# Last attention chunk reduced before its deviation is known, and first roundings moved to VectorE

## The edit

In the last chunk each block's mean is subtracted first (`last_centred`), its row maximum is taken from the centred rows into `c_lm`, and the two maxima are multiplied by the two reciprocal deviations in one operation. ScalarE multiplies the centred rows by the reciprocal deviation in place (`norm_y_last`), before the turn. The last low part of the weights is computed by VectorE before the global maximum's matmul is waited for instead of after the scale. The first half of the first integer chunk is rounded by VectorE, the other by ScalarE. In the down stage's first chunk the first third is scaled, signed and rounded in one VectorE operation; the other two thirds stay as they were.

```diff
@@ ScalarE
+            def norm_y_last(t):
+                act.wait_ge(l_xc_rdy, 2 * t + 2)
+                act.wait_ge(l_rstd_rdy, t + 1)
+                act.activation(yb[:, L % 2, t, :], yb[:, L % 2, t, :], ACT.Copy, scale=rstd2[:, t:t + 1]).then_inc(l_y_rdy, 1)
+
             def turned_y_last():
+                norm_y_last(0)
+                norm_y_last(1)
                 for t in range(2):
                     act.wait_ge(l_yT_ps, t + 1)
...
-            for d in range(KD):
-                act.activation(xqi[:, 0, d], yT[:, d, 0:CH], ACT.Copy, scale=c_ix).then_inc(xqi0_rdy if d == 0 else xqi_rdy, 1)
+            act.activation(xqi[:, 0, 1], yT[:, 1, 0:CH], ACT.Copy, scale=c_ix).then_inc(xqi_rdy, 1)
...
-            for g in range(3):
+            for g in range(1, 3):
                 k = slice(2 * g, 2 * g + 2)
                 act.activation(oq[:, 0, k], hid[:, k, 0:CD], ACT.Copy, scale=c_co).then_inc(oq0_rdy if g < 2 else oqa_rdy, 1)
@@ VectorE
-                def last_norm(t):
-                    dve.wait_ge(l_rstd_rdy, t + 1)
+                def last_centred(t):
                     if t == 0:
                         dve.wait_ge(yT_ps, L - 1)
-                    dve.tensor_scalar(yb[:, L % 2, t, :], xa[:, 2 * L + t, :], mv2[:, t, 0:1], rstd2[:, t:t + 1],
-                                      ALU.subtract, ALU.mult).then_inc(l_y_rdy, 1)
-
-                def last_max(t):
-                    dve.wait_ge(l_y_rdy, t + 1)
-                    return dve.tensor_reduce(ymx[:, L + t:L + t + 1], yb[:, L % 2, t, :], AX.X, ALU.max, apply_absolute_value=True)
+                    dve.tensor_scalar(yb[:, L % 2, t, :], xa[:, 2 * L + t, :], mv2[:, t, 0:1], None, ALU.subtract).then_inc(l_xc_rdy, 1)
+                    dve.wait_ge(l_xc_rdy, 2 * t + 1)
+                    dve.tensor_reduce(c_lm[:, t:t + 1], yb[:, L % 2, t, :], AX.X, ALU.max,
+                                      apply_absolute_value=True).then_inc(l_xc_rdy, 1)
 
                 last_stats(0)
+                last_centred(0)
                 last_stats(1)
-                last_norm(0)
-                last_max(0)
-                last_norm(1)
-                last_max(1).then_inc(ym_done, 1)
+                last_centred(1)
+                dve.wait_ge(l_xc_rdy, 4)
+                dve.wait_ge(l_rstd_rdy, 2)
+                dve.tensor_tensor(ymx[:, L:L + 2], c_lm, rstd2, ALU.mult).then_inc(ym_done, 1)
...
             dve.tensor_scalar(diag[:], ident[:], c_loc[:, 0:1], None, ALU.mult).then_inc(ydiag_rdy, 1)
+            weight_part(8)
             dve.wait_ge(ym_ps, 1)
             link(dve.tensor_reduce(c_all[:, 0:1], m_bank[:, 0:P], AX.X, ALU.max))
             link(dve.tensor_scalar(c_sx, c_all[:, 0:1], 1.0 / QMAX, EPS, ALU.mult, ALU.max))
             dve.reciprocal(c_ix, c_sx).then_inc(scales, 1)
-            weight_part(8)
+            dve.wait_ge(scales, 1)
             dve.wait_ge(yT_rdy, N)
+            dve.tensor_scalar(xqi[:, 0, 0], yT[:, 0, 0:CH], c_ix, None, ALU.mult).then_inc(xqi0_rdy, 1)
             dve.tensor_scalar(c_kg, c_sx, c_dn[:, 0:1], None, ALU.mult).then_inc(half_free[0], 1)
...
                 for g in range(3):
                     k = slice(2 * g, 2 * g + 2)
                     n = g + 1 if g < 2 else 1
-                    dve.wait_ge(oq0_rdy if g < 2 else oqa_rdy, n)
                     done_ = oqs0_rdy if g < 2 else oqs_rdy
-                    dve.tensor_tensor(oq[:, 0, k], oq[:, 0, k], sg[:, k], ALU.mult).then_inc(done_, 1)
+                    if g == 0:
+                        dve.wait_ge(scales, 5)
+                        dve.scalar_tensor_tensor(oq[:, 0, k], hid[:, k, 0:CD], c_co, sg[:, k], ALU.mult, ALU.mult).then_inc(done_, 1)
+                    else:
+                        dve.wait_ge(oq0_rdy if g < 2 else oqa_rdy, 1)
+                        dve.tensor_tensor(oq[:, 0, k], oq[:, 0, k], sg[:, k], ALU.mult).then_inc(done_, 1)
                     dve.wait_ge(done_, n)
                     dve.tensor_copy(oh[:, 0, k], oq[:, 0, k]).then_inc(oh0_rdy if g < 2 else oh_rdy, 1)
```

More of the change, by code:

```diff
@@ L182, in build @@
     mv2 = col(4).rearrange("p (t s) -> p t s", s=2)
+    c_lm = col(2)
     vp2, rstd2, nm2, nmr2 = col(2), col(2), col(2), col(2)
@@ L247, in build @@
         ydiag_rdy, ym_ps = sem("ydiag_rdy"), sem("ym_ps")
-        l_f_ps, l_x1_rdy, l_bn_done, l_mv_done, l_vp_done, l_rstd_rdy, l_y_rdy, l_yT_ps = map(
-            sem, ("l_f_ps", "l_x1_rdy", "l_bn_done", "l_mv_done", "l_vp_done", "l_rstd_rdy", "l_y_rdy", "l_yT_ps"))
+        l_f_ps, l_xc_rdy, l_x1_rdy, l_bn_done, l_mv_done, l_vp_done, l_rstd_rdy, l_y_rdy, l_yT_ps = map(
+            sem, ("l_f_ps", "l_xc_rdy", "l_x1_rdy", "l_bn_done", "l_mv_done", "l_vp_done", "l_rstd_rdy", "l_y_rdy", "l_yT_ps"))
         loc_rdy, all_rdy, chain, scales = map(sem, ("loc_rdy", "all_rdy", "chain", "scales"))
```

## The program it belongs to

```python
def act_qdq(x):                       # ACT_BITS = 16
    qmax = 2.0 ** (ACT_BITS - 1) - 1.0
    scale = jnp.maximum(jnp.max(jnp.abs(x)) / qmax, 1e-12)     # one scale of the whole tensor
    return jnp.clip(jnp.round(x / scale), -qmax - 1.0, qmax) * scale

def _L0_ffn_ref(x, w_gate, w_up, w_down):
    x = act_qdq(x)
    up = act_qdq(x @ lpbq_dequant(w_up).T)
    gate = act_qdq(x @ lpbq_dequant(w_gate).T)
    sig = fixed_qdq_u16(jax.nn.sigmoid(gate))
    gate = act_qdq(gate * sig)
    o = act_qdq(gate * up)
    return o @ lpbq_dequant(w_down).T

# x: (4, 1024, 256); w_gate, w_up: (768, 256); w_down: (256, 768)
x = x + jnp.tanh(g_xattn[0]) * _L0_xattn_ref(_layernorm(x, axis=-1), ctx_1024, ...)
x = x + jnp.tanh(g_ffn[0]) * _L0_ffn_ref(_layernorm(x, axis=-1), w_gate, w_up, w_down)
```

## The kernel as it stood

| | us |
|---|---|
| median of three runs | 445.87 |
| lowest and highest | 445.47, 446.4 |
| the profiled execution's own time | 446.07 |
| its span | 444.2 |
| PE busy | 428.3 (96%) |
| DVE busy | 336.4 (76%) |
| ACT busy | 290.0 (65%) |
| POOL busy | 116.2 (26%) |

### One profiled run, no edit

How to read it: one execution, slowest core, us unless ns; L and a number is a source line. 1 busy time by engine, 2 the same in 40 slices (tenths; PEclk the granted TensorE clock), 3 DMA queues, 4 the chain that set the end, 5 groups by cost and what they waited for, 6 DMA issues and landing times.

```text
span 444.2 us, 6830 instructions
## 1 busy us (share of the span) xinstructions
PE 428.3 (96%) x2432; PEld 294.7 (66%) x2432; DVE 336.4 (76%) x637; ACT 290.0 (65%) x376; POOL 116.2 (26%) x124
## 2 busy tenths in 40 slices
PE   4799999999999989999999999999999999999997
PEld 3688889988988878444444444444444444888886
DVE  5876669676574676884446799999988888997784
ACT  2577468667646254663443899996587778987750
POOL 1248435576749551100000024333000000000000
PEclk9999999999999999999999999999999999999999
DMA  7950002000200200200000000000000000334442
GB/s 235 327 183 0 1 2 94 2 1 2 94 1 0 96 1 2 94 0 0 0 0 1 0 0 0 1 0 1 0 0 0 0 0 23 120 123 141 142 142 72
DMA packets 20673, 21.14 MB, mean 48 GB/s; under 512 B 825, under 2 KB 20392, under 8 KB 20648
## 3 DMA queue, kind: packets, MB, share of 16 engines
q1 hardware_dynamic: 20628, 20.82, 14.8%
q10 hardware_dynamic: 20, 0.00, 0.0%
HBM read 12.43 MB, written 8.39 MB: 47 GB/s over the span
## 4 chain that ended last, share of the span: by engine, by line
PE 60%; issue 18%; DVE 14%; ACT 6%; DMA 1%; POOL 0%; ACTq 0%; POOLq 0%; DVEq 0%
PE ps L785 12%; PE ps L750 9%; PE ps L566 5%; PE ps L755 5%; PE ps L578 5%; PE ps L584 5%; PE ps L580 5%; DVE cols L1456 4%; PE ps L547 3%; DVE hid L1472 2%; ACT hid L1024 2%; PE ps L556 2%; PE ps L623 1%; PE ps L533 1%; PE ps L615 1%
## 5 line engine op out<-in xcount | busy, mean ns | idle before, releaser
L750 PE MATMUL ps<-xh,wuh 128*128 128x512 f16 x192 | 72.8, 379 | 0.8 <-DVE gq L1495 0.8
L750 PE MATMUL ps<-xh,wul 128*128 128x512 f16 x192 | 72.8, 379 | 0.0
L755 PE MATMUL ps<-xl,wuh 128*128 128x512 f16 x192 | 57.1, 379 | 0.0
L1435 DVE TENSOR_REDUCE cols<-hid x10 | 22.9, 2286 | 24.3 <-ACT hid L1001 24.3
L785 PE MATMUL ps<-wdh,oh 128*128 128x256 f16 x168 | 37.4, 273 | 0.0
L785 PE MATMUL ps<-wdl,oh 128*128 128x256 f16 x168 | 37.4, 273 | 0.0
L484 POOL PARTITION_ALL_REDUCE cols<-cols x4 | 1.5, 365 | 135.0 <-DVE cols L1395 129.2
L1001 ACT ACTIVATE hid<-ps 128x2048 f32 x10 | 18.7, 1875 | 27.5 <-PE ps L755 27.5
L750 PE MATMUL ps<-xh,wgh 128*128 128x512 f16 x96 | 36.4, 379 | 0.0
L750 PE MATMUL ps<-xh,wgl 128*128 128x512 f16 x96 | 36.4, 379 | 0.0
L750 PEld LDWEIGHTS ps<-xh,wuh 128*128 (+1 forms) x192 | 18.8, 98 | 24.1 <-issue 1.8
(11 more groups left out here) (225 smaller groups left out, 1009.7 us busy)
## 6 DMA issues: line engine op xcount, KB each, us to landing
x_scratch<-xa SPq DMA_DIRECT2D x4, 1024.0 KB, 4.4
xo<-x_scratch SPq DMA_DIRECT2D x16, 256.0 KB, 2.7
out_dram<-xo SPq DMA_DIRECT2D x15, 256.0 KB, 2.2
xa<-in_x SPq DMA_DIRECT2D x3, 1024.0 KB, 12.1
xa<-in_x SPq DMA_DIRECT2D x4, 256.0 KB, 4.9
wv<-in_L_xattn_W_qv SPq DMA_DIRECT2D x1, 1024.0 KB, 8.9
wr<-in_L_ffn_w_gate SPq DMA_DIRECT2D x1, 768.0 KB, 10.1
wr<-in_L_ffn_w_up SPq DMA_DIRECT2D x1, 768.0 KB, 11.4
```

The lines of the kernel that those rows point to most:

```text
L750: pe.matmul(ps[hf][:, q, :], w_[:, d, ds(k * P, P)], xh[:, d, n], start=d == 0 and w_ is wh, stop=False)
L755: mm = pe.matmul(ps[hf][:, q, :], wh[:, d, ds(k * P, P)], xl[:, d, n], start=False, stop=d == KD - 1)
L1435: dve.tensor_reduce(gmx[:, ds(k * 2 + hf, 1)], unit(hid, k, hf), AX.X, ALU.max, apply_absolute_value=True).then_inc(gm_done, 1)
```

## A guess before measuring

TensorE was taken to bound the kernel on both sides of the two changed places. 445.87 - 0.5 (attention end and gate start) - 0.45 (down stage) = 444.9 us; predicted 445.0 us, range 444.4 to 445.7.

## Timing with the edit

Run time stayed within half a per cent, down by 0.3%.

| | before | after |
|---|---|---|
| median, us (7 runs each) | 446.29 | 444.95 |
| lowest and highest | 445.47, 446.8 | 443.88, 445.4 |
| ratio, 95% interval | | 0.997 (0.9957 to 0.9982) |
| span of the profiled execution | 444.2 | 443.1 |

What follows compares the result with a forecast made beforehand.

Steps and rivals of the forecast that it cites:

- The down stage: Start of down stage: one VectorE operation, estimated 0.7 us, replaces two-engine rounding and signing; first matmul 0.45 us sooner, kept.
- The new order of the last chunk: Attention end: diagonal ready about 0.65 us sooner, near 181.1; its matmul near 181.7 against 181.77, behind two warming matmuls.
- The way to the other side: Attention end: ScalarE's scaling holds the diagonal's matmul 0.4 us past today's, single operations run slowly; about 446.3 us; slower 0.07.
- The first columns of the gate: Gate start: VectorE rounds 512 columns in estimated 0.5 us, ScalarE the other half side by side; residue about 0.5 us sooner.
- The gate runs TensorE-bound from there, so 0.5 us is kept.: From the residue at the gate's start onward: TensorE bounds the gate, so the 0.5 us gained is kept.

## Looking back

### Why the prediction came out right, and where its steps were off

The change made the kernel 1.34 us faster by the medians (446.29 to 444.95, ratio 0.997, interval 0.9957 to 0.9982); the prediction had 445.0 us, with about equal chances for more and for less than 0.89 us saved. The main cause is that two hand-overs between engines, in which TensorE did nothing useful, became shorter: 0.72 us at the end of the attention and 0.40 us at the start of the down stage, together the 1.1 us by which the span fell (444.2 to 443.1). The prediction had 0.5 and 0.45. That it came within 0.05 us of the measured time is luck: it counted from 445.87 us, the median of three runs, where seven have 446.29, and its saving of 0.95 us was too small; the two errors cancel.

A gain here is the difference of two starts in the spans before and after. The common mark of all traces is the statistics of the last chunk's first block (177.13 us before, 177.11 after), which stand just ahead of everything that the change moves.

- **The down stage.** Foretold: one operation of about 0.7 us right behind the last scale, the first matmul 0.45 us sooner, kept to the end. Right in its mechanism; the operation took 0.75 us, and the gain was 0.40 us both in the changed kernel and with this part put into the kernel before alone. From the first down matmul to VectorE's last operation it took 63.09 us in both of these and in the kernel before, so the gain was kept.
- **The new order of the last chunk.** Foretold: the diagonal (by which the rows' maximum is made global) 0.65 us sooner, its matmul only 0.07, because it stands behind a late second turn of the normed rows and two warming matmuls. The queue was the right reason, the loss was overstated: the diagonal came 0.74 us sooner and its matmul 0.23. ScalarE scaled a block in 0.51 us, not 0.55, and began at 180.28, about 0.1 us sooner than the turn foretold near 181.0 implies. The reciprocal of the scale gained more than the matmul's start (0.33 us; 0.31 from the common mark), since the maximum over the matmul's output began 0.43 us behind its start instead of 0.52. With this part alone TensorE's second token chunk of the gate came 0.31 us sooner. That the two warming matmuls cost most of the rest was shown by leaving them out, with two of the ten later ones: the diagonal's matmul then followed 0.13 us behind its diagonal, and the reciprocal came another 0.41 us sooner. The way to the other side that the prediction named, this matmul 0.4 us later than before, did not come.
- **The first columns of the gate.** Foretold: the residue (the low part of the first rounded tokens) 0.5 us sooner, and TensorE with it. The residue came 0.94 us sooner, from the 0.33 above and from 0.62 of the split rounding and the moved weights (alone in the kernel before); VectorE rounded its half in 0.48 us where 0.5 was foretold. This is the step that failed: TensorE doesn't follow the residue here. It issued its first gate matmul right behind the ten warming matmuls, and its second token chunk gained 0.74 us (0.72 from the common mark). With eight of them in place of ten it gained 0.17 us more.
- **The weights.** The prediction gave the moved weights no price. In the changed kernel VectorE rounds right behind the reciprocal, where they stood: with them put back there 0.29 us of the gain were lost (one execution), and the split rounding without the move is worth 0.12 us beside the new order alone.
- **"The gate runs TensorE-bound from there, so 0.5 us is kept."** Through the gate this holds: from its second token chunk to the reciprocal of its scale it took 62.76 us in both kernels. Behind it, between the gate's scale and the up scale, the chain of waits runs mainly through ScalarE and VectorE, so that TensorE is not what keeps the gain there. The stretch starts from the gate's scale and took 65.46 us before and 65.48 after. That it took the same in these two is in part luck: in six variants of the kernel it took 65.51 to 65.66 us in five and 64.61 in the sixth. With the new order alone and with the rounding and the weights alone, 0.17 and 0.20 us of their gain at the gate were gone at the up scale in the profiled execution. In the kernel after the chain begins so, with ScalarE back to back (start us, us, engine, output, line):

```profile
248.43 2.01 ACT ag L1039
...
250.52 2.00 ACT hid L1032
252.52 1.90 ACT gq L1021
```

The sum was 0.95 us where the traces have 1.1: the attention end was 0.22 too small, the down stage 0.05 too large. What none of the runs can tell by time is each part alone: the ratios 0.9996 (new order), 0.999 (rounding and weights) and 0.9989 (down stage) have intervals that include 1; their product, 0.9975, lies beside the 0.997 of the whole. That the whole is faster is shown by time; how it divides rests on the traces, one execution each.

### What to carry to other kernels

When a chain of small operations before a stage is shortened, look next at what stands in the in-order queue of the engine that waits for it: filler that was free while the chain was long is then what it waits for; here taking four such matmuls out of the changed kernel brought the gate forward by another 0.58 us, beside the 1.1 us of the change. Count from a common operation just ahead of the first one that moves, not from the start of the span, and split a change into its parts by such distances when each is below what repeated timing can resolve; then follow them to the end of the kernel, since a later stretch can differ from trace to trace by as much as a part brings (here by 0.2 us, once by 0.85). An independent operation behind a result costs nothing only as long as the same engine has no part in the next step (0.29 us here); the same work in the wait ahead of the result was free.

### What the runs showed of the hardware

TensorE ran its matmuls in order even where a later one had its data: the diagonal's matmul started 0.56 us behind its diagonal with two warming matmuls ahead of it and 0.13 us without. The Trainium skill says so of matmuls in "TensorE: Matmul & The Clock Gate", The mechanism (strict FIFO, no reordering); these traces agree.

The second finding was not expected. VectorE's product with maximum over 2048 columns took 3.94 us in the first unit of the up stage and 2.28 or 2.29 in all later ones. There GpSimd rounds a unit at the same time, and the traces read as if one of the two stood still until the other was through. The timeline of the kernel before at that place:

```profile
255.27 2.27 POOL L488 TENSOR_SCALAR gq<-hid,cols 128x2048 int16<-128x2048 f32 x1 [6.83 <-issue]
...
255.74 3.94 DVE L1472 CUSTOM_DVE_ANT_0 hid<-ag,sq 128x2048 f32<-128x2048 int16 x1
```

With one VectorE operation for the down stage's first third as the only change, in an execution where the attention ended 0.96 us late, the order was the other one:

```profile
256.70 2.29 DVE L1472 CUSTOM_DVE_ANT_0 hid<-ag,sq 128x2048 f32<-128x2048 int16 x1
...
256.92 3.92 POOL L488 TENSOR_SCALAR gq<-hid,cols 128x2048 int16<-128x2048 f32 x1 [7.51 <-issue]
```

Whoever starts second has the wait in its time. VectorE took its usual 2.29 us when it was first, and GpSimd's 3.92 us hold the wait, where later units took it 1.97. When GpSimd was first, the product ended 2.13 or 2.14 us behind GpSimd's end in all seven profiled executions, though GpSimd's own time was between 1.96 and 2.35 us. GpSimd's 2.27 us are themselves longer than 1.97: they begin while VectorE's operation before the product (254.49, 1.22 us) still runs. When GpSimd came last, VectorE was 1.65 us shorter, and the up scale came 0.85 us sooner against the gate's scale. The Trainium skill describes this in "SBUF — State Buffer", SBUF: two separate sides, as a lock on a shared pair of interfaces that is held for the whole instruction; these rows agree in the order and in the wait, but for 0.15 us: once let through, the product needed 2.13 or 2.14 us where it takes 2.29 when nothing holds it. These 0.85 us are more than any one part of this change brings. In all eight traces VectorE's product started 7.01 or 7.02 us behind the reciprocal of the gate's scale, while GpSimd's operation started between 6.47 and 7.23 us behind it, and only at 7.23 was it second. What moves GpSimd's start wasn't tried, and neither was the order forced.
